# Where a step's attention products stand in TensorE's order

## The edit

In each iteration of a unit the products of step j now come directly behind the scores of head 1. The step's first item, the scores of heads 2 and 3, the second item, any further items and the transpose of the maxima (`turn_max`, in step 7) follow them. No other engine's program is edited.

```diff
                     for h in range(HG):
                         if more(u, ahead):
                             score(u + ahead, (r + ahead) % 4, n, h)
+                        if h == 1:
+                            products(u, r, j)
                         if h % 2 and todo:
                             score_item(*todo.pop(0))
                     for item in todo:
                         score_item(*item)
                     if j == TURN and more(u, 1):
                         turn_max(u + 1, (r + 1) % 4)
-                    products(u, r, j)
                     if isinstance(u, int) and (u, j) in PROJECTS:
                         project(PROJECTS[u, j])
```

## What the kernel has to compute

```python
q, k = _rope(q, k)
scores = jnp.einsum('bqhd,bkhd->bhqk', q, k) * scale
scores = jnp.where(causal, -jnp.inf, scores)
attn = jax.nn.softmax(scores, axis=-1)
out = jnp.einsum('bhqk,bkhd->bqhd', attn, v).reshape(B, S, H * Dh)
...
x = x + attention(layernorm(x)) + experts(layernorm(x))
```

## Where the time went without the edit

| | |
|---|---|
| time, median of 3 (range) | 867.58 us (866.88 to 869.75) |
| the profiled execution | 872.16 us, span 870.2 us |
| TensorE matmuls busy | 729.5 us, 84% |
| VectorE busy | 580.3 us, 67% |
| ScalarE busy | 450.6 us, 52% |
| GpSimd busy | 257.7 us, 30% |
| on the chain that ended last: scores (line 1142) | 21% |
| the same: products (line 1157) | 18% |
| the same: maximum items (line 1118) and their masks (line 1125) | 7% and 3% |

### Profiler output for the unedited kernel

One profiled execution on the slowest core, in us unless ns is written; L12 is line 12 of the kernel. 1 busy time (PEld: TensorE's weight loads), 2 busy tenths in 40 slices (PEclk: granted clock), 3 DMA queues, 4 the chain that ended last, 5 costly groups with the idle time before them and its releaser, 6 DMA issues.

```text
span 870.2 us, 19208 instructions
## 1 busy us (share of the span) xinstructions
PE 729.5 (84%) x5654; PEld 426.9 (49%) x5654; DVE 580.3 (67%) x977; ACT 450.6 (52%) x1089; POOL 257.7 (30%) x305
## 2 busy tenths in 40 slices
PE   2867354877879799999979999899999987988897
PEld 1445332424333344444434444499999962433344
DVE  6552489457556677887757797756666666888544
ACT  2711100435455556766646676666667644556541
POOL 3354320536374531122111112100000025655632
PEclk9987555779797899999979999999999997979889
DMA  8146697106450406320330332112222242111534
GB/s 218 52 141 114 167 217 178 42 22 104 204 95 25 91 15 162 58 51 17 54 57 8 57 58 41 21 56 67 69 69 67 67 81 45 43 36 41 140 85 145
DMA packets 60743, 71.40 MB, mean 82 GB/s; under 512 B 9790, under 2 KB 47902, under 8 KB 60474
## 3 DMA queue, kind: packets, MB, share of 16 engines
q1 hardware_dynamic: 56588, 62.18, 31.6%
q0 software_dynamic: 4096, 8.40, 3.6%
HBM read 41.11 MB, written 26.67 MB: 78 GB/s over the span
## 4 chain that ended last, share of the span: by engine, by line
PE 69%; ACT 9%; DVE 7%; issue 5%; DMA 3%; another core or an unknown queue 3%; SPq 2%; POOL 1%; DVEq 0%; ACTq 0%; POOLq 0%
PE bank L1142 21%; PE bank L1157 18%; PE bank L1199 8%; PE bank L1217 8%; ACT probs L702 7%; PE bank L1118 7%; PE bank L1125 3%; DVE mx L864 3%; DMA early<-in_x 1%; DMA parts_d<-early 1%; ACT stack L673 1%; PE bank L1208 1%; PE bank L1084 1%; SPq L347 1%
## 5 line engine op out<-in xcount | busy, mean ns | idle before, releaser
L702 ACT ACTIVATE probs<-bank 128x512 f32<-128x512 f32 (+3 forms) x768 | 320.7, 494 | 286.0 <-PE bank L1142 231.2
L864 DVE TENSOR_REDUCE mx<-bank 128x2 f32<-128x1024 f32 (+3 forms) x320 | 344.7, 1114 | 113.2 <-PE bank L1125 68.9
L1142 PE MATMUL bank<-stack 64*128 64x512 f32 (+3 forms) x768 | 252.3, 454 | 69.5 <-ACT probs L702 36.7
L1142 PEld LDWEIGHTS bank<-stack 64*128 64x128 f32 x768 | 114.0, 197 | 265.5 <-ACT probs L702 158.8
L608 POOL TENSOR_SCALAR_AFFINE_SELECT probs<-probs 128x512 f32<-128x512 f32 x128 | 81.2, 635 | 481.1 <-ACT probs L702 327.7
L1118 PE MATMUL bank<-stack 64*128 64x512 f32 (+3 forms) x768 | 187.7, 420 | 4.5 <-DVE mx L864 4.3
L1157 PE MATMUL bank<-probs,vst 128*32 128x512 f32 (+3 forms) x1536 | 179.6, 542 | 1.3 <-POOL probs L608 1.2
L1118 PEld LDWEIGHTS bank<-stack 64*128 64x128 f32 x768 | 92.5, 207 | 13.6 <-DVE mx L864 11.8
L1199 PE MATMUL bank<-tiles_s,staged 128*128 128x128 f32 x576 | 78.5, 280 | 0.8 <-ACT tiles_s L707 0.8
L1217 PE MATMUL bank<-staged,q_high 128*128 128x128 f32 x576 | 77.1, 277 | 0.5 <-DVE k_high L965 0.5
L1125 PE MATMUL bank<-masks_b 64*128 64x128 bf16 (+1 forms) x1024 | 77.4, 218 | 0.0
(11 more groups left out here) (116 smaller groups left out, 436.9 us busy)
## 6 DMA issues: line engine op xcount, KB each, us to landing
stack<-parts_d SPq DMA_DIRECT2D x96, 128.0 KB
slots_in_d<-probs SPq DMA_DIRECT2D x1, 4608.0 KB, 20.6
tiles_s<-slots_in_d SPq DMA_DIRECT2D x72, 64.0 KB, 1.8
slots_out_d<-k_high SPq DMA_DIRECT2D x72, 64.0 KB, 1.5
early<-in_w_experts SPq DMA_DIRECT2D x1, 4112.0 KB, 19.3
parts_d<-early SPq DMA_DIRECT2D x8, 512.0 KB, 5.1
stack<-parts_d SPq DMA_DIRECT2D x64, 64.0 KB
heads_d<-xnT SPq DMA_DIRECT2D x124, 18.0 KB
```

Of the source, the lines that this page charges most:

```text
L702: nc.scalar.activation(probs[n % 3][:, h, q0:HALF], st_of(at)[:, 0:HALF - q0], ACT.Exp, scale=SCALE).then_inc(s["probs_made"], 1)
L864: v.tensor_reduce(to, src.rearrange("p g (a k) -> p g a k", k=w), AX_X, ALU.max, negate=True).then_inc(s["scores_read"], 1)
L1142: mm(st_of(at)[:, 0:HALF - q0], kstk[r][g][:, hp, kb * P:(kb + 1) * P], qstk[r][g][:, hp, c * HALF + q0:(c + 1) * HALF], start=True, stop=True
```

## On the chip

Slower: a run takes 5.0% more time than it did.

The changed kernel is slower: median 922.71 us (911.05 to 952.61, 10 runs) against 870.38 us (866.88 to 879.57, 10 runs), which is 1.050 times the time of before (95% interval 1.045 to 1.055). Five of the ten runs had a lower mean granted clock, 0.82 to 0.85 against 0.86 to 0.88, and are left out of this ratio, which is why the median lies above 1.050 times. The profiled execution took 920.09 us, its span is 918.1 us, 47.9 us longer than before.

What follows compares the result with a forecast made beforehand. The prediction took TensorE, in a ring with ScalarE and VectorE, to bound the attention stages. It added 30 turns at about 0.55 us, 16.5 us, to 867.6 us, giving 884 us, between 868 and 898.

Steps and rivals of the forecast that it cites:

- The direction and the place: Whole kernel: slower, chance 0.77, through VectorE's order where the products bank is copied out, after steps 3 and 11.
- a full-width step gains little: Full-width steps: head 3's 0.22 us wait for ScalarE mostly moves to head 1 of the next step, little gain expected.
- The way in which the kernel might have become faster: Some 100 full-width steps: 0.2 us waits for ScalarE vanish and copies hide there; about 860 us, chance of faster 0.14.
- the sum's last term: At the copies of the products bank: 30 turns at about 0.55 us net each, 16.5 us added.
- the new waiting: At each copy: read and copy, 2.3 us from item to copy's end, lie between two products; about 1.0 us more waiting.
- give-back: At each copy: nearly half of the 1.0 us returns, because ScalarE catches up meanwhile and waits for it shrink.
- The opening sentence: Attention stages: TensorE bounds the kernel as one of a ring, waiting for ScalarE; VectorE's maxima trail by an item or two.

## Review

### Why the prediction was right in direction and wrong in size

The main cause of the measured slowdown: in steps 0 and 4 of a unit (4 heads, 12 steps), the first steps behind its two copies, the products moved ahead of the item that VectorE reads next (an item is a block of untransposed scores that VectorE reads to reduce it to row maxima). These products wait for VectorE's copy of their bank, so copy, products, item and read became one serial loop, and VectorE idles 1.9 and 1.6 us behind the two copies. With the change made everywhere except in steps 0 and 4 the kernel took 1.020 times the time of before, with it made everywhere except in steps 3 and 11 it took 1.056 times, as much as with the whole change (1.050); and with one item put ahead of the products again in every step, 1.011.

**The direction and the place were right.** The prediction said slower, and named the two places in a unit where VectorE copies the products' bank out. With only the four steps around these places changed the kernel took 1.055 times the time of before, with only the other eight 1.013.

**That a full-width step gains little was right.** TensorE's wait for ScalarE was forecast to stay, moved by half a step. It was 0.22 us before and 0.23 us after, and one full-width step follows the next after 2.84 us (products at 371.40, 374.25 and 377.09), where it was 2.83 us (516.30, 519.13, 521.96). The way in which the kernel might have become faster, by these waits vanishing, did not happen: the wait moved from the fourth head of a step to the second head of the next, as forecast.

**The step that failed was the sum's last term: "about 1.0 us of new waiting for each copy, of which I give back nearly half", 0.55 us net.** In the steady part ahead of the expert tiles a unit grew from 29.2 to 31.9 us, so by 1.4 us net for each of its two copies: nothing is given back, and the new waiting itself was put too low. With no give-back the sum would have come to 867.6 + 30 x 1.0 = 898 us, with 1.4 us to some 910 us.

The give-back was argued from shrinking waits for ScalarE. These did shrink: TensorE's loads of the scores' weights waited for ScalarE 158.8 us before and 76.6 us after. But no unit got shorter by it, as other waits took their place, and ScalarE's own time idle for scores grew from 231.2 to 282.9 us. In steps 0 to 3, behind the first of the two copies, VectorE was busy 8.48 of 9.09 us before and could make up next to nothing; that stretch grew to 10.53 us with the same 8.44 us of work. The opening sentence, that TensorE bounds the attention stages and VectorE only trails, does not fit this third of a unit.

In steps 4 to 11, behind the second copy, VectorE was busy only three quarters of the time, so its fullness does not explain their growth from 20.12 to 21.40 us. They took 20.43 us with VectorE's copy put ahead of its read and 20.35 us with the products of steps 0 and 4 put back. Either edit opens the loop, and most of the 1.3 us is gone.

The Trainium skill, "Perfetto Trace Analysis", section "Optimization Strategy", says that a kernel can have several regimes in each of which another engine is the most contended, and that one should look for the gaps on that engine within its regime. The trace before agrees that the shares change with the stretch: VectorE is 67% busy over the span and 93% in steps 0 to 3.

**What the new waiting was put down to was part of it.** The prediction counted the read and the copy that come to lie between two products, that is, TensorE waiting for a late copy. That wait is there, and with the copy put ahead of its read in VectorE's program no product waited for it any more; yet the kernel still took 1.030 times the time of before. VectorE had exchanged one idle time for another, 1.53 us until the next item. The prediction followed the loop from item to copy and stopped there; it did not go on from the copy over the products to the next item and its read, though the diff moves these items too.

The Trainium skill, "PSUM — Partial Sum Buffer", section "Engine vs sequencer instructions", says that VectorE's queue is strictly first in, first out. The trace after agrees: the copy at 370.67 starts as the five reads from 365.00 on end, 5.75 us later, though its products, at 368.48, took only 0.43 us.

**Left open.** About 1% stays with an item ahead of the products, or with the changed order kept away from the four steps around the copies (1.011 and 1.013). In the first of these VectorE idles another 0.69 us in steps 0 to 3, behind products that stand ahead of the second item; that this is the whole 1% was not tested. With steps 0 and 4 alone put back 2.0% stay; there the copy still comes behind the read of an item, about 2 us after the start of its products, and how the 2.0% divide is not known. The part of the lower clock in the last units was not measured by itself.

### What to carry to other kernels

Before moving work in one engine's order, walk the whole loop through every engine that takes part, back to where it began: what is released by the moved work, what stands behind it, and who waits for that. Look up which engine is full in that very stretch and not over the span; a wait put on it is paid in full. A wait on an engine with time to spare may be hidden, but not where the others stand in the same loop: here steps 4 to 11 grew too, with VectorE at three quarters. When a long piece of work waits for another engine, put that engine's next input ahead of it: here one item ahead of the products was worth about 4% of the time.

### What the runs showed of the hardware

The granted clock of TensorE, a mean over its levels of 2.4 GHz (1.0) and 1.2 GHz (0.5), was lower in some stretches of the changed kernel, which the prediction did not reckon with. What that costs shows in its steady part, where the same work stands at either clock. These are steps 0 to 3 of two neighbouring units (length, then the busy time of TensorE, its weight loads, VectorE, ScalarE and GpSimd, the granted clock, the DMA share and GB/s):

```profile
360.14:370.67 10.53, 9.59 (x83) 4.41 (x83) 8.44 (x10) 6.54 (x18) 2.25 (x4) 1.00 0.65 90
392.07:403.88 11.81, 10.98 (x83) 4.87 (x83) 8.44 (x10) 6.54 (x18) 2.25 (x4) 0.86 0.54 91
```

The second is 1.3 us longer. The clock fell at the turn: behind 0.56 us of idle time TensorE's eight products at 392.94 took 1.94 us, where the same eight at 361.11 took 1.06 us behind 0.67 us of idle time. So about the same wait stands ahead of both, and the wait alone does not decide. Three of the last eight such stretches ahead of the expert tiles went this way in the changed kernel, beside the one with the longer gap; before, only the one with the gap did (0.71), and the other seven were at 1.00.

In the last units the loss was larger. From the copy after step 3 of the first unit behind the expert tiles to the end, the same matmuls (849 and 848 records) took 127.46 us of busy time before, at a granted clock of 0.86, and 137.25 us after, at 0.78; the stretch grew by 13.3 us. With the first item ahead of the products again, this stretch was:

```profile
722.10:876.50 154.40, 126.41 (x848) 57.03 (x848) 94.11 (x152) 71.51 (x169) 77.19 (x91) 0.86 0.29 74
```

The clock is that of before, and 4.5 us are lost in place of 13.3 us. But the lower clock there does not belong to the order of the turns as such. With the new order in steps 0, 3, 4 and 11 alone the kernel was as slow as the changed one, 1.055 times the time of before, yet this stretch took 156.48 us at 0.85, and the clock was lower early on instead (0.76 in the first units, where it was 0.85 before). Each of these is one execution, and no run set the clock by itself, so how much of the 13.3 us it took is not known.
